# Edge-constant products of a graph layer as 32-row tiles of the TensorE array, in pairs

### Which function is being tuned?

```python
HW = jnp.einsum('bnf,rfo->rbno', features, W[:, :F]) \
   + jnp.einsum('rd,rdo->ro', W_edges, W[:, F:])[:, None, None, :]
AHW = jnp.einsum('rbnm,rbmo->rbno', A, HW)     # A: A1, A2, shift, their transposes, identity
out = jnp.max(AHW, axis=0) + b
x = _layernorm(x + out, axis=-1)               # A1 = A2 = adj here
```

### What was edited?

The constants of the four relations now stand in one 128x128 tile, 32 rows for each relation, 24 of them used. To have the sums at hand on each group of 32 rows, GpSimd writes them four times side by side before the transpose, and the masks are copied to all four groups of rows. An edge product then reads only the 32 rows of its relation, from both operands. The edge product of positions 3 and 5 is no longer issued behind its own relation: it waits until the three products of the next position (4 or 6) are issued, and then both edge products follow each other, on different rows of the array and into different banks. The signal that the relation is complete moves with it. The products that make the constants add up in one tile, and the copies of the constants on VectorE shrink from 128x512 to 128x128.

```diff
-        c_hi = sb("c_hi", [P, len(OUTER), OUT], F32R)
-        c_rows = sb("c_rows", [P, len(OUTER), OUT], F32R)
+        masks = sb("masks", [P, C + 1])
+        chunk_mask4, lo_rows4 = masks[:, 0:C], masks[:, C:C + 1]
+        c_hi = sb("c_hi", [P, OUT], F32R)
+        c_rows = sb("c_rows", [P, OUT], F32R)
...
+            dve.memset(edge_lhs[:], 0.0).then_inc(edge_lhs_zero, 1)
             dve.wait_ge(tables_in, 16)
+            for n in range(4):
+                dve.tensor_copy(masks[n * Q:(n + 1) * Q, :], tables[0:Q, 3 * P:3 * P + C + 1]).then_inc(masks_done, 1)
...
-            dve.tensor_copy(c_hi[:], misc_ps[:]).then_inc(c_hi_done, 1)
+            dve.tensor_copy(c_hi[:], misc_ps[:, 0:OUT]).then_inc(c_hi_done, 1)
...
-                parts = sum_parts[odd][:, 0:4 * n].rearrange("p (b a n) -> p b a n", b=2, n=n)
-                pool.tensor_tensor(parts[:, 0, 1, :], sums[odd][:], sums_hi[:].bitcast(F32),
+                parts = sum_parts[odd][:].rearrange("p (b a n) -> p b a n", a=2, n=n)
+                first_parts = sum_parts[odd][:].rearrange("p (r b a n) -> p r b a n", r=4, b=2, a=2)[:, :, 0, 1, :]
+                pool.tensor_tensor(first_parts,
+                                   sums[odd][:].rearrange("p (a n) -> p a n", a=1).to_broadcast([P, 4, n]),
+                                   sums_hi[:].bitcast(F32).rearrange("p (a n) -> p a n", a=1).to_broadcast([P, 4, n]),
                                    ALU.subtract).then_inc(parts_done, 1)
                 pool.tensor_copy(parts[:, :, 0, :],
-                                 sums_hi[:].bitcast(F32).rearrange("p (a n) -> p a n", a=1).to_broadcast([P, 2, n])
+                                 sums_hi[:].bitcast(F32).rearrange("p (a n) -> p a n", a=1).to_broadcast([P, 8, n])
                                  ).then_inc(parts_done, 1)
...
-                    pe.matmul(misc_ps[:, n * OUT:(n + 1) * OUT], edge_lhs[:, n, :], w_edge[:, r, :],
-                              start=True, stop=True)
+                    pe.matmul(misc_ps[:, 0:OUT], edge_lhs[:, n, :], w_edge[:, r, :],
+                              start=n == 0, stop=n == len(OUTER) - 1)
...
                     op = product(ps, (w_hi[:, r, :], w_lo[:, r, :]), v_parts, True, r in X_RELS)
-                    if r in OUTER:
-                        op = pe.matmul(ps, c_rows[:, OUTER.index(r), :], sum_rows[:], start=False, stop=True)
-                    op.then_inc(rel_mm, 1)
+                    if r in X_RELS:
+                        op.then_inc(rel_mm, 1)
+                    elif q % 2 == 0:
+
+                        for p in (q - 1, q):
+                            rows = slice(OUTER.index(RELS[p]) * Q, (OUTER.index(RELS[p]) + 1) * Q)
+                            pe.matmul(rel_ps[p % 4][:], c_rows[rows, :], sum_rows[rows, :], start=False, stop=True
+                                      ).then_inc(rel_mm, 1)
```

More of the change, by code:

```diff
@@ L72, in graph_layer @@
         side_mask = tables[0:EDGE, P:3 * P].rearrange("p (s n) -> p s n", s=2)
-        chunk_mask = tables[:, 3 * P:3 * P + C]
-        lo_rows = tables[:, 3 * P + C:3 * P + C + 1]
         w = sb("w", [P, N_REL, OUT])
@@ L137, in graph_layer @@
         pads_zero = sem("pads_zero")
+        edge_lhs_zero = sem("edge_lhs_zero")
         edge_lhs_done = sem("edge_lhs_done")
+        masks_done = sem("masks_done")
         c_mm = sem("c_mm")
@@ L310, in spread_sums @@
                                    misc_ps[:, 0:P].rearrange("p (q c) -> p q c", q=4), ACT.Copy,
-                                   scale=chunk_mask[:, k:k + 1]).then_inc(sum_rows_done, 1)
+                                   scale=chunk_mask4[:, k:k + 1]).then_inc(sum_rows_done, 1)
             def start_max(g):
@@ L331, in step @@
                     act.wait_ge(c_done, 2)
+                    act.wait_ge(masks_done, 4)
                     start_max(g)
@@ L392, in _ @@
             dve.memset(zeros[:], 0.0).then_inc(pads_zero, 1)
+            dve.memset(edge_lhs[:], 0.0).then_inc(edge_lhs_zero, 1)
             dve.wait_ge(tables_in, 16)
+            for n in range(4):
+                dve.tensor_copy(masks[n * Q:(n + 1) * Q, :], tables[0:Q, 3 * P:3 * P + C + 1]).then_inc(masks_done, 1)
             dve.wait_ge(edges_in, 2 * 16)
+            dve.wait_ge(edge_lhs_zero, 1)
             for n, r in enumerate(OUTER):
-                dve.tensor_scalar(edge_lhs[:, n, :], side_mask[:, 0 if r in Y_RELS else 1, :], edges[:, r:r + 1],
-                                  None, ALU.mult).then_inc(edge_lhs_done, 1)
+                dve.tensor_scalar(edge_lhs[:, n, n * Q:(n + 1) * Q], side_mask[:, 0 if r in Y_RELS else 1, 0:Q],
+                                  edges[:, r:r + 1], None, ALU.mult).then_inc(edge_lhs_done, 1)
             split_xt(0, 0)
@@ L402, in _ @@
             dve.wait_ge(c_mm, 1)
-            dve.tensor_copy(c_hi[:], misc_ps[:]).then_inc(c_hi_done, 1)
+            dve.tensor_copy(c_hi[:], misc_ps[:, 0:OUT]).then_inc(c_hi_done, 1)
             dve.tensor_copy(c_col[:], xt_ps[:, 0:len(X_RELS)]).then_inc(c_done, 1)
             dve.wait_ge(c_hi_done, 1)
-            dve.scalar_tensor_tensor(out=c_rows[:], in0=c_hi[:].bitcast(F32), scalar=lo_rows,
-                                     in1=misc_ps[:].rearrange("p (r o) -> p r o", o=OUT),
+            dve.wait_ge(masks_done, 4)
+            dve.scalar_tensor_tensor(out=c_rows[:], in0=c_hi[:].bitcast(F32), scalar=lo_rows4,
+                                     in1=misc_ps[:, 0:OUT],
                                      op0=ALU.mult, op1=ALU.add).then_inc(c_done, 1)
```

### What did one profiled run look like?

How to read it: one execution, slowest core, us unless ns; L and a number is a source line. 1 busy time by engine, 2 the same in 40 slices (tenths; PEclk the granted TensorE clock), 3 DMA queues, 4 the chain that set the end, 5 groups by cost and what they waited for, 6 DMA issues and landing times.

```text
span 246.8 us, 4859 instructions
## 1 busy us (share of the span) xinstructions
PE 214.6 (87%) x934; PEld 160.8 (65%) x934; DVE 207.2 (84%) x428; ACT 165.8 (67%) x463; POOL 181.0 (73%) x192
## 2 busy tenths in 40 slices
PE   0398099799999999999999999999999999999930
PEld 0154068468686878787787778787878687877820
DVE  0226268899999999999999999999999999999761
ACT  2227262978869696859694969687885969593601
POOL 3001388797969899969898898989996989796110
PEclk9999869999999999999999999999999999999995
DMA  6999999998999998999999998999899999701011
GB/s 136 191 214 200 195 206 193 201 166 190 186 223 187 213 207 180 195 223 198 169 216 201 222 192 197 201 217 206 184 186 229 189 202 195 130 0 43 3 44 42
DMA packets 63015, 43.01 MB, mean 174 GB/s; under 512 B 4192, under 2 KB 54752, under 8 KB 63008
## 3 DMA queue, kind: packets, MB, share of 16 engines
q1 hardware_dynamic: 62880, 42.68, 93.5%
q0 software_dynamic: 128, 0.26, 0.5%
HBM read 38.73 MB, written 4.19 MB: 174 GB/s over the span
## 4 chain that ended last, share of the span: by engine, by line
PE 38%; SPq 20%; DMA 12%; issue 11%; DVE 8%; ACT 7%; POOLq 0%; DVEq 0%; ACTq 0%
SPq L202 17%; DMA xs<-in_x_dram 8%; PE rel_ps L657 6%; DMA blocks<-in_adj_dram 5%; PE rel_ps L658 4%; PE rel_ps L659 4%; PE y_ps L657 3%; DVE best L422 3%; PE y_ps L659 3%; PE y_ps L658 3%; PE z_ps L658 3%; PE z_ps L659 3%; PE z_ps L657 3%; PE rel_ps L741 2%; ACT a_hi L257 2%
## 5 line engine op out<-in xcount | busy, mean ns | idle before, releaser
L550 POOL TENSOR_TENSOR a_lo<-a,a_hi 128x512 fp32r<-128x512 f32 x60 | 76.3, 1293 | 1.6 <-ACT a_hi L257 1.6
L375 DVE STREAM_TRANSPOSE at<-blocks 128x512 f32<-128x512 f32 x64 | 44.0, 692 | 14.3 <-DMA blocks<-in_adj_dram 14.3
L267 ACT ACTIVATE at_hi<-at 128x512 fp32r<-128x512 f32 x64 | 40.9, 640 | 2.9 <-DVE at L375 2.9
L257 ACT ACTIVATE a_hi<-a 128x512 fp32r<-128x512 f32 x64 | 39.5, 617 | 4.8 <-DMA a<-in_adj_dram 4.8
L557 POOL TENSOR_TENSOR at_lo<-at,at_hi 128x512 fp32r<-128x512 f32 x30 | 38.2, 1295 | 1.4 <-ACT at_hi L267 1.4
L564 POOL TENSOR_TENSOR x_lo<-xs,x_hi 128x512 fp32r<-128x512 f32 x15 | 21.2, 1415 | 21.3 <-ACT x_hi L277 21.3
L277 ACT ACTIVATE x_hi<-xs 128x512 fp32r<-128x512 f32 x15 | 9.5, 632 | 39.8 <-DMA xs<-in_x_dram 39.8
L425 DVE TENSOR_TENSOR best<-rel_ps,best 128x512 f32<-128x512 f32 x48 | 32.9, 685 | 2.8 <-PE rel_ps L741 1.6
L285 ACT ACTIVATE o<-t,shift,rstd 128x128 f32<-128x128 f32 x62 | 25.7, 483 | 12.9 <-DVE shift L468 12.6
L594 POOL TENSOR_TENSOR rstd<-var_eps,neg_half 128x4 f32<-128x4 f32 x16 | 16.3, 1021 | 14.1 <-DVE var_eps L462 14.1
L657 PE MATMUL y_ps<-at_hi,x_hi 128*128 128x512 f32 x60 | 26.3, 438 | 0.0
(11 more groups left out here) (74 smaller groups left out, 510.2 us busy)
## 6 DMA issues: line engine op xcount, KB each, us to landing
a<-in_adj_dram SPq DMA_DIRECT2D x64, 256.0 KB, 4.8
blocks<-in_adj_dram SPq DMA_DIRECT2D x64, 256.0 KB, 8.3
xs<-in_x_dram SPq DMA_DIRECT2D x64, 64.0 KB, 6.1
out_dram<-o SPq DMA_DIRECT2D x64, 64.0 KB, 2.7
w<-in_w_dram SPq DMA_DIRECT2D x1, 448.0 KB, 10.8
bias<-in_b_dram SPq DMA_DIRECT2D x4, 64.0 KB, 5.8
tables<-in_tables_dram POOLq DMA_DIRECT2D x1, 194.5 KB, 4.0
w_edge<-in_w_dram POOLq DMA_DIRECT2D x1, 56.0 KB, 5.4
```

Source lines behind the costliest of these rows:

```text
L257: act.activation(a_hi[odd][:, j, :], a[odd][:, j, :], ACT.Copy, accum_out=sums[odd][:, j:j + 1]).then_inc(a_hi_done, 1)
L267: act.activation(at_hi[odd][:, k, :], at[odd][:, k, :], ACT.Copy, accum_out=sums[odd][:, C + k:C + k + 1]).then_inc(at_hi_done, 1)
L375: dve.transpose(at[odd][:, k, :], blocks[odd][:, :, k * Q:(k + 1) * Q]).then_inc(at_tr, 1)
L550: pool.tensor_tensor(a_lo[odd][:, j, :], a[odd][:, j, :], a_hi[odd][:, j, :].bitcast(F32), ALU.subtract).then_inc(a_lo_done, 1)
```

### How fast was the old version?

| | us |
|---|---|
| median of 3 runs | 248.46 (247.34 to 248.65) |
| profiled execution: its span, the only time recorded for it | 246.8 |
| TensorE busy, 934 products and transposes | 214.6 (87%) |
| VectorE busy, 428 instructions | 207.2 (84%) |
| ScalarE busy, 463 instructions | 165.8 (67%) |
| GpSimd busy, 192 instructions | 181.0 (73%) |
| edge products, line 741, 64 of them | 25.4 busy, 397 ns each |

### What was predicted before the run?

No single bound was seen in the steady stretch: TensorE busy 39.5 and VectorE 39.0 of 40 us. Little of the 7.7 us saved counted, and refills of up to 5.1 us were partly absorbed: 249.2 us, range 246.5 to 252.8.

### Faster or slower?

The kernel now needs 0.57% more time.

The kernel became slower by a little: 250.18 us (median of 20 runs, 248.37 to 250.64) against 248.66 us before, ratio 1.0057 with a 95% interval of 1.0041 to 1.0072. The profiled execution took 249.89 us, its span is 248.1 us. All ratios here are taken over the fast executions, and are not exactly the quotients of the medians beside them.

A forecast was written before the change was run, and what follows sets the result against it.

The forecast's parts named there:

- No change: Whole kernel: time within 0.5% of before, forecast 249.2 us, chance 0.41, against faster 0.22 and slower 0.37.
- narrower constants at the start: At the kernel's start: constants four times narrower on VectorE, said to save some tenths of a microsecond.
- the sum: The prediction's adding up of small savings, and refills partly absorbed by waits, to 249.2 us.
- faster edge products would not shorten the steady graphs: Steady graphs: TensorE loses 0.48 us per graph, 7.7 us over 16, but little of it lies on the path.
- the change between the whole array and 32-row tiles costs more than the pair saves: Around each pair on TensorE: two refills may cost 0.32 us, more than the 0.24 saved.
- the last wait: Second wait of TensorE for VectorE in a graph; refills behind it were said to be absorbed by nothing.
- The fear that the refills come to 5.1 us over 16 graphs: Strongest opposing case: refills behind the last wait cost 16 x 0.32 = 5.1 us, giving 253.5 us, slower.
- the later signals reach VectorE while it still works on earlier ones: Relations 3 and 5: their later signals were said not to make VectorE wait; no cost was given.

### Why was the prediction right about the size and wrong about the reasons?

**The outcome.** The kernel went from 248.66 to 250.18 us, ratio 1.0057. No change was called likeliest, at 249.2 us in a range of 246.5 to 252.8, with 0.37 for slower. The time lies in the range; the side called likeliest was missed by a little.

**The main cause.** The last graph became 1.18 us longer, 10.62 to 11.80 us from last maximum to last maximum, and nothing follows that could take this up. TensorE's time in the steady graphs was worth nothing. Of the 1.18 us, 0.65 come from the pairing: the first relation of a pair is signalled only after the next relation's products, and VectorE waits for it. The other 0.53 come from the 32-row tiles. Three costs were added and one gain at the start hides a part of them. The steps, each from one kernel to the next, with the median time; the other columns, in us too, are read from one profiled execution of each, by the starts of the last maxima:

| step | median us | second graph ends | next 13 graphs | last graph |
|---|---|---|---|---|
| kernel before | 248.65 | 55.13 | 170.29 | 10.62 |
| narrower constants at the start alone | 247.60 | 53.87 | 169.64 | 10.61 |
| and pairs with late signals, whole array, sums written once | 248.98 | 54.47 | 170.79 | 11.26 |
| and sums written four times | 249.22 | 54.75 | 170.52 | 11.27 |
| and 32-row tiles: the kernel after | 250.18 | 54.68 | 170.84 | 11.80 |

The last column is sharp: in the eight profiled executions it is 10.61 to 10.74 us without pairs, 11.26 and 11.27 with whole pairs, 11.78 and 11.80 with tiles. The medians say the same with more noise. The middle columns have to be read with care: the profiled execution of the second row, 246.83 us, was the fastest of its twelve. The pairing is the largest step: putting each edge product back behind its own relation took the kernel from 248.98 to 247.60 us, 1.38 us, of which the last graph shows 0.65; where the rest lies is not shown. The steps under 1 us are not apart by their intervals of about 0.3% to either side, and their size depends on the order: the other way round the tiles cost 0.42 us (248.98 to 249.40) and the copies 0.78 (249.40 to 250.18).

**Luck.** The time lies in the range partly by luck. The late signals and the wider copies stood at nothing in the sum, and the gain at the start, 1.05 us, was larger than the some tenths that were expected, and cancelled most of the 1.38 us of the pairing.

**Right: faster edge products would not shorten the steady graphs.** It was argued that TensorE waits for VectorE before the last two relations and that nobody waits for TensorE. With all edge products left out, 248.42 us remained (ratio 0.9983, interval 0.9958 to 1.0008); TensorE's busy time in 40 us fell from 39.5 to 36.9 us and turned into waits for VectorE, 6.6 us for the maximum and 4.5 us for the split of at. That kernel keeps the narrower constants and the wider copies, so the time alone is not a clean comparison; the shortest period between graphs, 12.96 to 12.98 us against 12.94 to 12.95 with tiles, says it by itself.

**Right in kind, small in size: the change between the whole array and 32-row tiles costs more than the pair saves.** Two refills of 0.16 us were set against 0.24 saved, 0.08 net per pair. Measured, a pair costs 0.63 us and two whole products 0.47, 0.16 net: the distances around a pair are 0.32, 0.43 and 0.34 us instead of 0.23. Behind the last wait, where a pair stands in the place of one product, 0.32 more per graph were feared, and 0.40 were measured (0.63 - 0.23). The Trainium skill, "TensorEngine Tiling (Array Packing)", Key Properties, says that a change of the tiling mode drains the engine; this trace agrees by those distances. What fills those distances is not shown. The fear that the refills come to 5.1 us over 16 graphs did not come true: with whole pairs the shortest period is 12.95 us, with tiles 12.94 to 12.95. They count at the end, where the last graph is 0.53 us shorter without tiles.

**Wrong: "the later signals reach VectorE while it still works on earlier ones".** This holds in the steady graphs, where VectorE never waits for an edge product, and was read from one of them. In the first graph VectorE has no work of a graph before, and in the last graph none of a next one, so there the signals come too late. After the change VectorE waits 2.2 us in the first graph and 0.68 and 0.54 us in the last; before it waited 1.6 and 0.2. The last graph takes 10.61 us without pairs, 11.26 with whole pairs and 11.80 with tiles. That stands at the very end.

The first graph's delay is largely absorbed. Its last maximum starts at 38.96 us with pairs and at 37.67 without, but in seven of the eight profiled executions the second graph's last maximum starts 11.44 to 11.46 us after ScalarE begins on x, which waits for the load of x (in the eighth 11.67). In these two, ScalarE begins at 43.01 and 42.41 us. The 0.60 us that are left at the end of the second graph are thus a difference in when a load lands; whether the late signals have a part in that is not shown.

**Missing: the wider copies of the sums on GpSimd.** They were in the diff and not in the sum. They add 0.05 and 0.04 us per graph, which looks like nothing beside GpSimd's idle time. But the addition of the bias behind them starts that much later, and from the second graph on VectorE's split of at ends 1.14 to 1.16 us after that addition ends, in every trace. Where GpSimd's next subtraction falls into the split, it ends about 0.55 us after that one instead. So the one seems to wait for the other, though no semaphore joins them. The shortest period between graphs follows the width in every run: 12.86 to 12.91 us with narrow copies, 12.94 to 12.99 with wide ones, whatever the edge products do. What this is worth in time is less clear, because only a part of the graphs are at the shortest period. The kernel before with the wide copies alone took 249.85 us against 248.73 (ratio 1.0029, interval 0.9998 to 1.0060); the narrow copies gave 0.78 us with tiles and 0.24 with whole pairs. One more thing varies: the number of graphs whose split of at is lengthened to 2.6 to 2.7 us by GpSimd's next subtraction. In the profiled executions it is 0 before, 3 after, 5 with whole pairs and narrow copies, 7 without edge products, and each of these graphs takes 13.27 to 13.37 us. The Trainium skill, "SBUF — State Buffer", Terms, names a port pair that these two engines share and that one holds for a full instruction while the other is blocked; the trace agrees with its 1.15 and 0.55 us, but no run here tells a port from another cause.

**Too small: the narrower constants at the start.** Some tenths were expected. With all else taken back the kernel took 247.60 us, 1.05 us below before (ratio 0.9955, interval 0.9929 to 0.9982). The copies of the constants on VectorE take 0.28 and 0.35 us instead of 0.65 and 0.75, and the second graph ends 1.26 us earlier (53.87 against 55.13). But that end follows a load of x, for which ScalarE waits until 42.41 instead of 43.69 us; why the load lands earlier is open.

### What carries over to other kernels?

A time saved on an engine is worth what the engine's waiters lose by it; to leave the work out altogether measures that bound before any rebuilding. Delaying a signal must be costed in the first and the last pass as well as in a steady one: there the waiting engine has no other work. In the first pass a later wait can still take the loss up; at the end nothing does. Small preparations that a rearrangement adds on a helper engine need a place in the sum even when that engine shows idle time.

### What did the runs show of the hardware?

- Two 32-row products on different rows and banks run at the same time: one stretch of 0.50 us for both (0.49 each). Going to them from whole-array products and back costs 0.32, 0.43 and 0.34 us between starts instead of 0.23, so two are no gain over two whole ones (0.63 us against 0.47).
- VectorE's two splits of at (128x512 each), 1.49 to 1.54 us together behind a GpSimd addition with narrow copies ahead of it, take 1.58 to 1.62 with wide ones, and 2.60 to 2.74 us in graphs where GpSimd's next subtraction falls into them. They end 1.14 to 1.16 us after the addition, or 0.55 us after that next subtraction.
